# The last four steps of a graph-attention kernel, tile by tile in five units

## The edit

The last four steps (not two) go tile by tile, in the order of tiles 4, 5, 7, 6, and the epilogue has five units, with tiles 7 and 6 each a unit of their own. All masks are made ahead of the epilogue on ScalarE, and all five late weights in a row on VectorE. The inverse deviation is exp(-0.5 ln(var + eps)) on ScalarE instead of a power on GpSimd; one table set is loaded at the start in place of the first Exp. The banks of PSUM stay as they were. The core of the diff:

```diff
-BY_TILE = 2
-UNITS = [(0, 2), (2, 4), (4, 7), (7, 8)]
+BY_TILE = 4
+LAST_TILES = (4, 5, 7, 6)
+BANKS = [(0, 2), (2, 4), (4, 7), (7, 8)]
+UNITS = [(0, 2), (2, 4), (4, 6), (7, 8), (6, 7)]
...
-            for n, (lo, hi) in enumerate(UNITS):
-                pool.wait_ge(s_var, n + 1)
-                nc.gpsimd.tensor_tensor(rstd[:, lo:hi], var_eps[:, lo:hi], minus_half[:, 0:hi - lo], ALU.pow)\
-                    .then_inc(s_rstd, 1)
...
-            act.wait_ge(s_ones, 1)
-            nc.scalar.activation(f[:, 0:1], ones[:, 0:1], ACT.Exp)
+            nc.scalar.preload_act_table_set("natural_log_exp_and_others")
...
-            for i in range(1, NB - 3):
+            for i in range(1, NB):
                 if i in HALVED:
...
+            def inverse_deviation(n):
+                lo, hi = UNITS[n]
+                act.wait_ge(s_var, n + 1)
+                act.wait_ge(s_const, 2)
+                nc.scalar.activation(ln_var[:, lo:hi], mean_var[:, lo:hi, 1], ACT.Ln, bias=eps[:, :]).then_inc(s_ln, 1)
+                act.wait_ge(s_ln, n + 1)
+                nc.scalar.activation(rstd[:, lo:hi], ln_var[:, lo:hi], ACT.Exp, scale=-0.5).then_inc(s_rstd, 1)
...
             copy_transposed(0)
             copy_transposed(1)
-            masks(NB - 3).then_inc(s_mask, 1)
-            masks(NB - 2).then_inc(s_mask, 1)
-            masks(NB - 1).then_inc(s_mask, 1)
             exp_h(0)
             exp_h(1)
+            inverse_deviation(0)
+            inverse_deviation(1)
             copy_transposed(2)
-            copy_transposed(3)
             normalise_unit(0)
             exp_h(2)
+            copy_transposed(3)
+            normalise_unit(1)
             exp_h(3)
-            normalise_unit(1)
+            inverse_deviation(2)
+            copy_transposed(4)
+            inverse_deviation(3)
+            exp_h(4)
             normalise_unit(2)
+            inverse_deviation(4)
...
-                after(last)
-                nc.vector.tensor_scalar(var_eps[:, lo:hi], mean_var[:, lo:hi, 1], EPS, None, ALU.add).then_inc(s_var, 1)
+                last.then_inc(s_var, 1)
...
             sums(0)
             sums(1)
-            late_weights(NB - 5)
-            late_weights(NB - 4)
-            late_weights(NB - 3)
-            late_weights(NB - 2)
+            for i in range(NB - 5, NB):
+                late_weights(i)
             scale_h(0)
             positive(0)
             scale_h(1)
             positive(1)
-            late_weights(NB - 1)
             residual(0)
             residual(1)
             statistics(0)
...
             shift_unit(0)
             shift_unit(1)
             sums(2)
-            sums(3)
             scale_h(2)
             positive(2)
+            sums(3)
+            residual(2)
+            statistics(2)
             scale_h(3)
-            residual(2)
             positive(3)
-            statistics(2)
+            variance(2)
+            sums(4)
             residual(3)
-            variance(2)
             statistics(3)
+            shift_unit(2)
             variance(3)
-            shift_unit(2)
+            scale_h(4)
+            positive(4)
             normalise(3)
+            residual(4)
+            statistics(4)
+            variance(4)
+            normalise(4)
...
-                if i == NB - 4:
-                    project(0)
-                    project(1)
-
-            for t in tiles_of(NB - 1):
-                for i in range(NB - BY_TILE, NB):
-                    wait_for_weights(i, t)
+
+            def products_of(t, lo, hi):
+                for i in range(NB - BY_TILE + lo // 2, NB - BY_TILE + hi // 2):
+                    pe.wait_ge(s_z, NB)
+                    wait_for_weights(i, T // 2)
                     for k in range(2):
                         last = pair_product(i, k, t)
-                if t + 1 in (UNITS[2][1], UNITS[3][1]):
-                    last.then_inc(s_acc, 1)
+                return last
+
+            first, second, third, fourth = LAST_TILES
+            products_of(first, 0, 8)
+            project(0)
+            project(1)
+            products_of(second, 0, 8).then_inc(s_acc, 1)
+            products_of(third, 0, 6)
             transposes(2)
+            products_of(third, 6, 8).then_inc(s_acc, 1)
+            products_of(fourth, 0, 4)
+            project(2)
             transposes(3)
-            project(2)
+            products_of(fourth, 4, 8).then_inc(s_acc, 1)
             project(3)
+            transposes(4)
+            project(4)
```

More of the change, by code:

```diff
@@ L35 @@
 PAIRS = (NB - FULL) // 2
-BY_TILE = 2
-UNITS = [(0, 2), (2, 4), (4, 7), (7, 8)]
+BY_TILE = 4
+LAST_TILES = (4, 5, 7, 6)
+BANKS = [(0, 2), (2, 4), (4, 7), (7, 8)]
+UNITS = [(0, 2), (2, 4), (4, 6), (7, 8), (6, 7)]
 NU = len(UNITS)
-STORE_ORDER = [0, 1, 2, 3]
 WARM = (5, 4, 4)
@@ L95, in build @@
         over_n = sb("over_n", [P, P])
-        minus_half = sb("minus_half", [P, 3])
+        eps = sb("eps", [P, 1])
         wa_t = sb("wa_t", [P, D + 2])
@@ L138, in build @@
         mean_var = sb("mean_var", [P, T, 2])
-        var_eps = sb("var_eps", [P, T])
+        ln_var = sb("ln_var", [P, T])
         rstd = sb("rstd", [P, T])
@@ L163, in place @@
             if in_a[c]:
-                return next((n, t - lo) for n, (lo, hi) in enumerate(UNITS) if lo <= t < hi)
+                return next((n, t - lo) for n, (lo, hi) in enumerate(BANKS) if lo <= t < hi)
             return t // 3, t % 3
@@ L228, in build @@
         s_var = sem("variances_ready")
+        s_ln = sem("logarithms_of_variances_ready")
         s_rstd = sem("rstd_ready")
@@ L260, in _ @@
             rows = out.rearrange("(p t) d -> p t d", t=T)
-            for n, (lo, hi) in sorted(enumerate(UNITS), key=lambda unit: STORE_ORDER.index(unit[0])):
+            for n, (lo, hi) in enumerate(UNITS):
                 sp.wait_ge(s_o[n], 1)
@@ L280, in _ @@
             nc.gpsimd.memset(x_mean[:, D:E], TINY)
-            nc.gpsimd.memset(minus_half[:, :], -0.5).then_inc(s_const, 1)
-            pool.wait_ge(s_const, 2)
-            for n, (lo, hi) in enumerate(UNITS):
-                pool.wait_ge(s_var, n + 1)
-                nc.gpsimd.tensor_tensor(rstd[:, lo:hi], var_eps[:, lo:hi], minus_half[:, 0:hi - lo], ALU.pow)\
-                    .then_inc(s_rstd, 1)
+            nc.gpsimd.memset(eps[:, :], EPS).then_inc(s_const, 1)
         @block.scalar
         def _(act):
-            act.wait_ge(s_ones, 1)
-            nc.scalar.activation(f[:, 0:1], ones[:, 0:1], ACT.Exp)
+            nc.scalar.preload_act_table_set("natural_log_exp_and_others")
             act.wait_ge(s_kq, 1)
@@ L528, in sums @@
                 dve.wait_ge(s_acc, n + 1)
-                nc.vector.tensor_tensor(s[:, lo:hi, :], merged[:, lo:hi, :],
-                                        acc_a[:, n, 0:(hi - lo) * E].rearrange("p (t e) -> p t e", e=E), ALU.add)\
+                bank, k = place(NC - 1, lo)
+                new = acc_a[:, bank, k * E:(k + hi - lo) * E].rearrange("p (t e) -> p t e", e=E)
+                nc.vector.tensor_tensor(s[:, lo:hi, :], merged[:, lo:hi, :], new, ALU.add)\
                     .then_inc(s_s, 1)
```

## The program it belongs to

```python
Wh = x @ W                                  # x: 8192 x 128, W: 128 x 128
s_key, s_qry = Wh @ a1, Wh @ a2
e = leaky_relu(s_qry[:, None] + s_key[None, :], 0.2)
attention = softmax(where(adj > 0, e, -1e9), axis=1)      # adj: 8192 x 8192 int32
y = x + elu(attention @ Wh)
out = (y - mean(y)) / sqrt(var(y) + 1e-5)                 # over the 128 columns
```

## Baseline

| | us |
|---|---|
| time, median of 3 runs (149.31 to 149.96) | 149.72 |
| time of the profiled execution | 149.38 |
| its span, slowest core (146.5 to 147.6 over the cores) | 147.6 |
| TensorE matmul busy | 132.2 |
| VectorE busy | 124.4 |
| ScalarE busy | 97.1 |
| GpSimd busy | 3.7 |

### One profiled run, no edit

One profiled execution on the slowest core, in us unless ns is written; L12 is line 12 of the kernel. 1 busy time (PEld: TensorE's weight loads), 2 busy tenths in 40 slices (PEclk: granted clock), 3 DMA queues, 4 the chain that ended last, 5 costly groups with the idle time before them and its releaser, 6 DMA issues.

```text
span 147.6 us, 3040 instructions; the slowest of 8 cores (146.5 to 147.6 us)
## 1 busy us (share of the span) xinstructions
PE 132.2 (90%) x1102; PEld 127.3 (86%) x1102; DVE 124.4 (84%) x303; ACT 97.1 (66%) x169; POOL 3.7 (2%) x13
## 2 busy tenths in 40 slices
PE   7979599999999998999999999999999999988500
PEld 7848599999899988999999998999999999988300
DVE  0566798699989799999999799999999996596570
ACT  4265965888777777876665769699999710920541
POOL 2000000000000000000000000000000000003030
PEclk9999999999999999999999999999999999999975
DMA  6799999999999999999999999999999930000112
GB/s 95 195 318 315 345 328 313 364 331 323 343 321 305 302 320 359 344 303 325 329 362 331 300 310 345 305 356 347 323 334 336 355 135 0 0 0 4 36 36 71
DMA packets 12399, 38.61 MB, mean 262 GB/s; under 512 B 1376, under 2 KB 2144, under 8 KB 12384
## 3 DMA queue, kind: packets, MB, share of 16 engines
q1 hardware_dynamic: 12384, 38.41, 80.0%
HBM read 37.88 MB, written 0.52 MB: 260 GB/s over the span
## 4 chain that ended last, share of the span: by engine, by line
PE 46%; DMA 23%; DVE 10%; SPq 7%; issue 5%; ACT 4%; POOL 2%; ACTq 0%; DVEq 0%; POOLq 0%
PE acc_a L647 26%; DMA adj<-adjT 23%; PE acc_b L647 19%; SPq L258 4%; SPq L244 3%; DVE wts L436 2%; ACT mask L305 2%; DVE wts L444 2%; POOL rstd L285 2%; DVE stats L568 1%; DVE x_all L544 1%; DVE x_all L561 1%; DVE x_acc L468 1%; PE acc_b L720 1%; ACT x_all L373 1%
## 5 line engine op out<-in xcount | busy, mean ns | idle before, releaser
L305 ACT ACTIVATE mask<-adj 128x1024 bf16<-128x1024 int32 (+1 forms) x65 | 66.6, 1033 | 21.5 <-DMA adj<-adjT 20.7
L647 PE MATMUL acc_a<-z_all,wts 128*128 128x129 f32 x640 | 75.3, 276 | 3.9 <-DVE wts L436 3.0
L647 PEld LDWEIGHTS acc_a<-z_all,wts 128*128 128x128 f32 x640 | 72.8, 192 | 5.8 <-issue 3.6
L436 DVE SCALAR_TENSOR_TENSOR wts<-r,u,mask 128x1024 f32<-128x1024 f32 (+1 forms) x50 | 60.7, 1238 | 6.2 <-ACT mask L305 5.5
L647 PE MATMUL acc_b<-z_all,wts 128*128 128x129 f32 x384 | 44.8, 276 | 0.6 <-DVE wts L436 0.5
L647 PEld LDWEIGHTS acc_b<-z_all,wts 128*128 128x128 f32 x384 | 43.6, 192 | 1.6 <-issue 0.8
L322 ACT ACTIVATE z_all<-x_all,z_all 128x128 f32<-128x128 f32 x64 | 24.0, 387 | 0.0
L444 DVE SCALAR_TENSOR_TENSOR wts<-r,u,mask 128x512 f32<-128x512 f32 x32 | 21.7, 746 | 2.7 <-ACT mask L305 2.7
L414 DVE SCALAR_TENSOR_TENSOR dot<-x_all,k_key 128x128 f32<-128x128 f32 x64 | 14.8, 288 | 1.4 <-DMA x_all<-x 1.3
L361 ACT ACTIVATE s_t<-acc_b 128x256 f32<-128x256 f32 (+2 forms) x4 | 1.3, 381 | 12.8 <-PE acc_b L710 12.8
L468 DVE TENSOR_TENSOR x_acc<-x_acc,x_all 128x1024 f32<-128x1024 f32 x6 | 7.3, 1220 | 0.0
(11 more groups left out here) (62 smaller groups left out, 50.0 us busy)
## 6 DMA issues: line engine op xcount, KB each, us to landing
adj<-adjT SPq DMA_DIRECT2D x64, 512.0 KB, 17.4
x_all<-x SPq DMA_DIRECT2D x16, 256.0 KB, 15.8
out<-x_all SPq DMA_DIRECT2D x2, 128.0 KB, 1.8
out<-x_all SPq DMA_DIRECT2D x1, 192.0 KB, 2.4
wa_t<-WTa SPq DMA_DIRECT2D x1, 65.0 KB, 1.8
w_in<-W SPq DMA_DIRECT2D x1, 64.0 KB, 16.5
out<-x_all SPq DMA_DIRECT2D x1, 64.0 KB, 2.3
```

The lines of the kernel that those rows point to most:

```text
L305: return nc.scalar.activation(mask[:, i % MASK_SLOTS, lo:hi], adj[:, i % ADJ_SLOTS, lo:hi], ACT.Relu, scale=OPEN)
L436: return nc.vector.scalar_tensor_tensor(out=wts[:, i % W_SLOTS, lo:hi], in0=r[:, lo:hi], scalar=u[:, i:i + 1], in1=mask[:, i % MASK_SLOTS, ...
L647: return nc.tensor.matmul(acc(c, t), lhs, z_all[:, j, :], start=j == START[c] and place(c, t)[1] == 0, stop=j == END[c] - 1, skip_group_ch ...
```

## Expected

TensorE bounds the kernel to about 125 us, then three engines passing work. Sums 1.9 us earlier, mostly given back (last normalised tile 144.6 against 144.48 us); last store saves 0.4: net 0.3, 149.4 us, range 148.2 to 150.6.

## On the chip

The edit saved 0.72% of the run time.

The changed kernel takes 148.42 us (median), before 149.72 us; the ratio is 0.9928, 95% interval 0.9906 to 0.995, that is 0.75 to 1.41 us less. The profiled execution's span is 146.8 us on the slowest core, before 147.6.

A forecast was written before the change was run, and what follows sets the result against it.

The forecast's parts named there:

- the outcome that had 0.34: Whole kernel: the changed kernel is faster than before by more than 0.5%; chance 0.34.
- The earlier start: Late epilogue: the third unit's sums start near 134.2 us instead of 136.06, 1.9 us earlier.
- each inverse deviation on ScalarE: Epilogue: two 211 ns activations and a hand-over replace a 704 ns GpSimd power and an addition, about 0.4 us less each.
- most is given back: Late epilogue: TensorE's waits and one unit more put the last normalised tile at 144.6 us, against 144.48 before.
- ten tile products are thus still due: TensorE after 134.2 us: ten products remain, some 2.3 us that before had been done.
- the store: Kernel end: the last store goes alone instead of second of two, saving about 0.4 us.
- The way to the other side: Late epilogue: two TensorE waits and fourth and fifth unit hand-overs take half as long again, 150.7 us; slower had 0.26.

## Review

### Why the prediction was right, and which term was too small

**The main cause.** The kernel is 0.72% faster because the late epilogue starts 2.1 us earlier: the third unit's sums come 9.06 us instead of 11.16 us after the first unit's transposes. Of that, 0.41 us is left when the last store is issued, and another 0.43 us comes from the shorter time from that issue to the end. Two parts of the change bring the earlier start, and each alone gains about as much as the whole. With the masks and the late weights ahead alone, the kernel took 148.11 us (ratio 0.9913); with Ln and Exp on ScalarE alone, 148.26 us (0.9939); with both and the four units of before, 147.12 us (0.9858). The third part, the order by tiles and the fifth unit, gives back half: the whole change takes 148.42 us (0.9928).

**The forecast and the outcome.** The prediction was 149.4 us, 148.2 to 150.6, and gave its highest chance, 0.40, to a change within 0.5%. The measured 148.42 us lies in that range near its lower edge; it is the outcome that had 0.34. The gain, 1.08 us by the ratio, is over three times the 0.3 us forecast. The mechanism was right in the main. That the time still fell in the range owes something to luck: the range was 2.4 us wide, and one term of the sum was short by more than the whole forecast gain.

**The earlier start was right.** The prediction gave 134.2 us for the third unit's sums; they start at 134.15. It gave 0.4 us for each inverse deviation on ScalarE. Measured from the first variance's end to the second unit's shift, two of them in a row are 0.76 us shorter. It took 211 ns for each activation; the Exp takes 203 ns, the Ln, which has its bias in memory, 292. The Trainium skill, "ScalarE: Activation LUTs", section "Rules for kernel authors", budgets about 0.3 us for an ACTIVATE with its bias as a pointer. The trace agrees with that for the Ln. The Trainium skill, the same page, section "Table sets: the hidden batching unit", says that one set holds both functions, so that one load does. The trace agrees: it shows one load, at the start, and none later.

**That most is given back was right, the reason only in part.** The prediction blamed ten tile products still due behind TensorE's waits, one unit more, and the fact that VectorE sums a unit only after the projection of the one before is scaled. The waits are there, 1.31 and 1.18 us, and TensorE's last product ends 14.16 us after the first transposes instead of 11.15. But with all ten products moved ahead of the waits the stretch from the first transposes to the last store's issue stayed at 19.55 us (19.57 with the change): with VectorE's order as it is, their place costs next to nothing. With VectorE's sums of the fourth unit moved ahead of scaling the third unit's projection it fell to 18.67 us. So the step that failed is "ten tile products are thus still due" as a cost. The order on VectorE, which turns the units into round trips one behind the other, is half of the 1.64 us by which the change's stretch exceeds the 17.93 us of both other parts with four units; the other half stays open.

**The mis-sized term is the store.** The prediction let the last store save 0.4 us, because it is issued alone and not second of two, and added 0.12 us for a later last normalisation: 0.3 us in all. Counted from the first transposes, the last normalisation ends 0.04 us earlier in the mean of the eight cores, and the issue behind it does save 0.37 us. But besides, the time from the issue to the end falls from 2.57 to 2.14 us, another 0.43 us that the sum did not have. In every measured kernel with five units it is 1.97 to 2.14 us, in every one with four 2.51 to 2.60 (means of eight cores). With four units the last store of 64 KB follows one of 192 KB by 0.4 us, and the single cores take 2.17 to 2.81 us. With five it follows one of 64 KB by 0.8 us (1.94 to 2.35 us), and by 1.0 us with the power on GpSimd (1.95 to 1.99 us on every core). That the size or the distance of the store ahead is what shortens the landing fits this, but was not tried by itself. The terms make 0.84 us, inside the measured 0.75 to 1.41 us; what is missing to 1.08 us was not traced.

**A term the prediction lacked is the clock.** On four of eight cores the granted clock had fallen to 0.50 (1.2 GHz) when the fifth unit was transposed and projected. That work took 0.44 us longer there, and the last issue came 19.74 to 19.82 us after the first transposes instead of 19.34 to 19.36.

**The way to the other side**, a slower kernel at 150.7 us, was that the waits and hand-overs take half as long again. That did not happen in the changed kernel. With the GpSimd power put back into it, TensorE's first wait was 2.06 us instead of 1.31, four cores lost some 2 us more with the clock at 0.50 behind that wait, and the kernel took 151.26 us, slower than before. The order by tiles pays nothing by itself here, and with the slower inverse deviation it costs more than all that the masks and weights ahead had won.

### What to carry to other kernels

Cutting the end of a kernel into smaller units does not by itself shorten it. Here VectorE started the fourth unit only after the third had been round three engines, and moving one sum ahead of one scaling won 0.8 us. When a change has several parts, time each part alone: two of these three were worth 2.05 us of the stretch together, and the third cost 1.64 of it and won 0.46 us back behind the last store's issue. Judge work placed behind a wait at both clocks: with the GpSimd power put back, twelve matmul instructions behind a wait took 2.04 to 2.79 us on four of eight cores and 1.50 us on the others.

### What the runs showed of the hardware

- The granted clock fell from 1.00 to 0.50 at the end on all eight cores, but not at the same point of the same program: in the changed kernel 15.1 to 15.6 us after the first transposes on four cores, in time to slow the fifth unit, and at 16.7 us or later on the others, when TensorE had finished. With the GpSimd power in it, the clock fell as early as 10.5 to 11.4 us on four cores; on one of them twelve instructions behind a wait of 2.06 us took 2.76 us at 0.50 of the clock, 1.50 us at full clock. The Trainium skill, "TensorE: Matmul & The Clock Gate", section "HAM oscillation — how this bites in real kernels", describes matmuls that start slow after the engine has waited for a DMA. These runs agree that it happens behind a wait, here one for VectorE, and do not show why one core falls earlier than another.
- An ACTIVATE on two columns takes 0.28 to 0.30 us as Ln with a bias from memory, and 0.20 us as Exp without. GpSimd's power on the same columns took 0.70 us.
- The load of ScalarE's table took 1.28 us in the trace, before, with Exp and no Ln in the program, and after, with the set that holds both.
